# Attention recommender: residual product on four tiles, one bank for transposes and dense part, output weighing on Pool

**Profile.** One profiled execution on the slowest core, in us unless ns is written; L12 is line 12 of the kernel. 1 busy time (PEld: TensorE's weight loads), 2 busy tenths in 40 slices (PEclk: granted clock), 3 DMA queues, 4 the chain that ended last, 5 costly groups with the idle time before them and its releaser, 6 DMA issues.

```text
span 9068.9 us, 407058 instructions
## 1 busy us (share of the span) xinstructions
PE 7694.8 (85%) x175360; PEld 4974.0 (55%) x175360; DVE 5070.8 (56%) x9416; ACT 4197.5 (46%) x7427; POOL 3205.2 (35%) x3401
## 2 busy tenths in 40 slices
PE   5888888888888888888888888888888888888888
PEld 3555555555555555555555555555555555555555
DVE  4555555555555555555555555555555555555555
ACT  3444444444444444444444444444444444444444
POOL 6243342433423324334243242332433424334230
PEclk9999999999999999999999999999999999999999
DMA  4444444444445445445454444444444444444454
GB/s 99 103 113 106 110 114 103 112 106 109 113 100 115 108 105 116 104 107 113 103 114 112 105 113 101 112 110 106 113 106 112 111 105 113 106 109 112 102 115 91
DMA packets 741693, 981.23 MB, mean 108 GB/s; under 512 B 173610, under 2 KB 588599, under 8 KB 740151
## 3 DMA queue, kind: packets, MB, share of 16 engines
q1 hardware_dynamic: 412470, 737.70, 34.6%
q0 software_dynamic: 106496, 109.26, 5.9%
q10 hardware_dynamic: 221184, 109.08, 5.8%
HBM read 116.47 MB, written 0.07 MB: 13 GB/s over the span
## 4 chain that ended last, share of the span: by engine, by line
PE 75%; issue 7%; ACT 6%; DMA 4%; ACTq 4%; SPq 3%; POOL 1%; DVE 0%; POOLq 0%; DVEq 0%
PE qk_ps L315 14%; PE o_ps L368 13%; PE s_ps L382 12%; PE o_ps L345 11%; PE d_ps L416 8%; PE v_ps L333 8%; PE t_ps L355 3%; DMA k_bd<-qk_sb 3%; ACTq L494 3%; PE t_ps L396 3%; SPq L220 3%; ACT x L537 2%; ACT by_field L481 2%; ACT x L482 1%; ACT qk_sb L462 1%
## 5 line engine op out<-in xcount | busy, mean ns | idle before, releaser
L288 POOL DMA_INDIRECT rows<-in_table,idx_now x3328 | 3182.6, 956 | 1057.6 <-issue 990.4
L567 DVE TENSOR_REDUCE row_max<-s_ps 128x16 f32<-128x416 f32 x1536 | 908.7, 592 | 3686.3 <-PE s_ps L382 3629.9
L315 PE MATMUL qk_ps<-x,w_k 64*64 64x416 f32 x6144 | 1522.1, 571 | 1224.9 <-ACT x L537 938.7
L368 PEld LDWEIGHTS o_ps<-pt_bd,v_sb 128*32 128x32 f32 x49152 | 1138.5, 112 | 1124.5 <-issue 878.7
L462 ACT ACTIVATE qk_sb<-qk_ps 128x832 f32<-128x832 f32 x1536 | 1324.4, 862 | 683.0 <-PE qk_ps L318 625.6
L279 POOL TENSOR_TENSOR idx_now<-idx_in,offs_sb 128x52 int32<-128x52 int32 x64 | 21.1, 330 | 4540.6 <-DMA idx_in<-in_idx 4537.8
L455 ACT ACTIVATE e_sb<-e_sb 128x416 f32<-128x416 f32 x1536 | 848.1, 552 | 1513.9 <-DVE e_sb L569 1500.9
L318 PE MATMUL qk_ps<-x,w_q 64*64 64x416 f32 x6144 | 1529.7, 575 | 0.0
L368 PE MATMUL o_ps<-pt_bd,v_sb 128*32 128x104 f32 x49152 | 1501.3, 261 | 21.7 <-DMA pt_bd<-pt_sb 9.7
L333 PEld LDWEIGHTS v_ps<-w_v,x 64*64 64x64 f32 x49152 | 1150.8, 146 | 637.8 <-issue 631.4
L345 PE MATMUL o_ps<-x,w_r 64*64 64x416 f32 x6144 | 1488.8, 562 | 1.4 <-ACT x L537 1.0
(11 more groups left out here) (44 smaller groups left out, 3683.3 us busy)
## 6 DMA issues: line engine op xcount, KB each, us to landing
pt_bd<-pt_sb SPq DMA_DIRECT2D x3072, 128.0 KB
k_bd<-qk_sb SPq DMA_DIRECT2D x3072, 104.0 KB
x_dnn<-by_field ACTq DMA_DIRECT2D x256, 256.0 KB
rows<-in_table,idx_now POOLq DMA_INDIRECT x3328
x_dnn<-by_field ACTq DMA_DIRECT2D x256, 160.0 KB
x_all<-in_xt SPq DMA_DIRECT2D x64, 39.0 KB
idx_in<-in_idx SPq DMA_DIRECT2D x65, 26.0 KB, 3.1
w_emb<-in_w SPq DMA_DIRECT2D x2, 832.0 KB
```

The source lines that it names most:

```text
L288: pool.indirect_dma_start(out=rows[:, f, half], out_offset=None, in_=table, in_offset=bass.IndirectOffsetOnAxis(ap=idx_now[:, 2 * f + e:2 ...
L315: pe.matmul(qk_ps[halves[1 - e], 1, 0:COLS], w_k[half, l, :], src[half, c, :, 0:FIELDS], start=True, stop=True)
L368: last = pe.matmul(o_ps[quads[b], 0, g * QCOLS:(g + 1) * QCOLS], v_sb[u % VSLOTS][:, e, g, HD * h:HD * h + HD], pt_bd[u // 2 % 2][:, :, u ...
```

**Old kernel.**

| | before |
|---|---|
| median of three runs | 9071.03 us (9065.57 to 9110.9) |
| profiled execution | 9070.68 us, span 9068.9 us |
| mean granted TensorE clock | 0.944 |
| PE busy | 7694.8 us (85%) |
| VectorE busy | 5070.8 us (56%) |
| ACT busy | 4197.5 us (46%) |
| Pool busy | 3205.2 us (35%) |

**Reference program.**

```python
logit = relu(X @ lin_W + lin_b)                     # 16384 examples, 39 features
emb = emb_tables[arange(26), sparse_idx]            # 26 fields x 64, tables of 10000 rows
att = emb
for l in range(3):                                  # per layer; 2 heads of 32
    q, k, v = (heads(att @ w[l]) for w in (Wq, Wk, Wv))
    out = softmax(q @ k.T) @ v                      # 26 x 26 per example and head
    att = relu(unheads(out) + att @ Wres[l])
h = relu(concat([X[:, 26:], emb.reshape(B, -1)]) @ dnn_W1 + dnn_b1)
h = relu(h @ dnn_W2 + dnn_b2)                       # 1677 -> 256 -> 128
return sigmoid(logit + concat([att.reshape(B, -1), h]) @ out_W)
```

**Change tried.** The residual product of a chunk is cut into two sets of eight pairs, each with a bank of its own. The second set is written with its halves exchanged, so that four matmuls of 208 columns use all four 64x64 tiles; the attention output of that set is written likewise, and its pairs change halves in each layer. The bank for this comes from putting transposes, dense part and final sums into one, td_ps. The 26 matmuls of the output go: Pool multiplies each chunk of the last layer by the output weights (before the gathers of groups 4 to 6 and behind them), VectorE sums over the fields four slots later, and `pick` adds the partitions, with halves exchanged for the second set. ACT's copies of transposed groups stand behind the relu of the slot, the transfers into x_dnn go from ACT's queue to SyncE's, and each engine's loop carries a hint for its back edge.

```diff
-ATT_SLOT, FINAL_SLOT, SIGMOID_SLOT = 0, 8, 9
+WEIGH, FINAL_SLOT, SIGMOID_SLOT = 4, 8, 9
...
+EARLY_SLOT, LATE_SLOT = 15, 17
...
+WEIGH_BEFORE = {4: (0,), 5: (1, 2), 6: (3,)}
...
-        s_ps, o_ps, t_ps, d_ps = (banks(n) for n in ("s_ps", "o_ps", "t_ps", "d_ps"))
...
+        o_ps = banks("o_ps", SETS)
+
+        s_ps, td_ps = banks("s_ps"), banks("td_ps")
...
-            with eng.Fori(0, ITERATIONS - 1) as it:
+
+            with nc.Fori(0, ITERATIONS - 1, engines=bass.OrderedEngineSet([eng.engine]), hint_back_edge=True) as it:
...
+                i, there = turn(it, s, EARLY_SLOT, ahead=1)
+                if there:
+                    wait(sp, x0_ready, i * GROUPS + EARLY_TWINS // 2)
+                    sp.sem_inc(sp_cleared, 1)
+                    wait(sp, dnn_done, i)
+                    sp.sem_inc(sp_cleared, 1)
+                    for e, half in enumerate(halves):
+                        for t in range(2):
+                            sp.dma_start(x_dnn[halves[t], 0:EARLY_TWINS, e, :],
+                                          by_field[half, t:2 * EARLY_TWINS:2, :]).then_inc(early_loaded, 16)
+                i, there = turn(it, s, LATE_SLOT, ahead=1)
+                if there:
+                    wait(sp, x0_ready, (i + 1) * GROUPS)
+                    sp.sem_inc(sp_cleared, 1)
+                    for e, half in enumerate(halves):
+                        for t in range(2):
+                            sp.dma_start(x_dnn[halves[t], EARLY_TWINS:, e, :],
+                                          by_field[half, 2 * EARLY_TWINS + t::2, :]).then_inc(late_loaded, 16)
...
+            def weigh(it, c):
+                wait(pool, x_ready, it * UNITS + ((LAYERS - 1) * CHUNKS + c + 1))
+                pool.wait_ge(ow_att_loaded, 32)
+                wait(pool, att_done, it * CHUNKS + (c + 1))
+                pool.sem_inc(cleared, 1)
+                pool.tensor_tensor(weighed[c % 2][:, :, :], x[:, c, :, 0:FIELDS],
+                                   ow_att_sb[:, :].unsqueeze(1).to_broadcast([PE_ROWS, CHUNK, FIELDS]),
+                                   ALU.mult).then_inc(weighed_done, 1)
+                pool.wait_ge(weighed_done, it * CHUNKS + (c + 1))
+                pool.sem_inc(cleared, 1)
+
+            def gather(it, first, weighing):
...
+                    if weighing:
+                        for c in WEIGH_BEFORE.get(g, ()):
+                            weigh(it - 2, c)
...
+            gather(0, True, False)
+            gather(1, False, False)
+            with pool.Fori(2, ITERATIONS) as it:
+                gather(it, False, True)
+                for c in range(4, CHUNKS):
+                    weigh(it - 2, c)
+            for it in range(ITERATIONS - 2, ITERATIONS):
+                for c in range(CHUNKS):
+                    weigh(it, c)
...
-                    for half in halves:
-                        pe.matmul(o_ps[half, 0, 0:COLS], w_r[half, l, :], src[half, c, :, 0:FIELDS],
-                                  start=True, stop=False, skip_group_check=True)
-
-
-
-                i, there = turn(it, s, ATT_SLOT, ahead=-1)
-                if there:
-                    wait(pe, x_ready, (i + 1) * UNITS)
-                    pe.wait_ge(ow_att_ready, 2)
-                    for f in range(FIELDS):
-                        last = pe.matmul(t_ps[quads[f % 4], 0, 0:PAIRS], ow_att_sb[:, f, :],
-                                         x[:, :, :, f].rearrange("p c n -> p (c n)"),
-                                         start=f < 4, stop=f >= FIELDS - 4, skip_group_check=True)
-                    last.then_inc(att_done, 1)
+
+                    for t in range(SETS):
+                        for e, half in enumerate(halves):
+                            pe.matmul(o_ps[halves[e ^ t], t, 0:SCOLS], w_r[half, l, :], src[half, c, t * SET:(t + 1) * SET, 0:FIELDS],
+                                      start=True, stop=False, skip_group_check=True)
 
...
+                        t, at = divmod(g, QUADS // SETS)
                         for b in range(BLOCKS):
                             e, h = divmod(b, HEADS)
-                            last = pe.matmul(o_ps[quads[b], 0, g * QCOLS:(g + 1) * QCOLS],
+                            last = pe.matmul(o_ps[quads[b ^ (t * HEADS)], t, at * QCOLS:(at + 1) * QCOLS],
...
+                            wait(pe, h2_ready, i)
                         for f in fields:
-                            last = pe.transpose(t_ps[:, 0, (f % 4) * PAIRS:(f % 4 + 1) * PAIRS], rows[:, f, :], ident[:, :])
...
+                            wait(pe, x0_ready, (i + 1) * GROUPS)
...
+                    for t in range(SETS):
+                        pe.matmul(sum_ps.rearrange("p (c t n) -> p c t n", t=SETS, n=SET)[:, :, t, :], pick[:, t:t + 2],
+                                  att_sb[:, :].rearrange("p (c t n) -> p c t n", t=SETS, n=SET)[:, :, t, :],
+                                  start=False, stop=True, skip_group_check=True)
...
+                i, there = turn(it, s, SIGMOID_SLOT, ahead=-1)
+                if there:
+                    wait(act, final_done, i + 1)
+                    act.activation(lin[:, :], td_ps[0:2, 0, 3 * PAIRS:4 * PAIRS], ACT.Relu, bias=lb_sb[:, 0:1]).then_inc(lin_ready, 1)
+
+                i, u, n, there = unit(it, s)
+                if there:
+                    l, c = divmod(u, CHUNKS)
+                    wait(act, o_done, n + 1)
+
+                    if l == 0 and not (isinstance(i, int) and i == 0):
+                        wait(act, weighed_done, (i - 1) * CHUNKS + (c + 1))
+                    act.activation(x[:, c, :, 0:FIELDS].rearrange("p (t n) f -> p t n f", t=SETS),
+                                   o_ps[:, :, 0:SCOLS].rearrange("p t (n f) -> p t n f", f=FIELDS), ACT.Relu).then_inc(x_ready, 1)
...
-                i, there = turn(it, s, EMBED_SLOT + EARLY_TWINS // 2, ahead=1)
-                if there:
-                    wait(act, x0_ready, i * GROUPS + EARLY_TWINS // 2)
-                    act.sem_inc(act_cleared, 1)
-                    wait(act, dnn_done, i)
-                    act.sem_inc(act_cleared, 1)
-                    for e, half in enumerate(halves):
-                        for t in range(2):
-                            act.dma_start(x_dnn[halves[t], 0:EARLY_TWINS, e, :],
-                                          by_field[half, t:2 * EARLY_TWINS:2, :]).then_inc(early_loaded, 16)
-                i, there = turn(it, s, EMBED_SLOT + GROUPS, ahead=1)
-                if there:
-                    wait(act, x0_ready, (i + 1) * GROUPS)
-                    act.sem_inc(act_cleared, 1)
-                    for e, half in enumerate(halves):
-                        for t in range(2):
-                            act.dma_start(x_dnn[halves[t], EARLY_TWINS:, e, :],
-                                          by_field[half, 2 * EARLY_TWINS + t::2, :]).then_inc(late_loaded, 16)
...
-                i, u, n, there = unit(it, s)
-                if there:
-                    l, c = divmod(u, CHUNKS)
-                    wait(act, o_done, n + 1)
-                    act.activation(x[:, c, :, 0:FIELDS], o_ps[:, 0, 0:COLS].rearrange("p (n f) -> p n f", f=FIELDS), ACT.Relu).then_inc(x_ready, 1)
...
+                        act.activation(by_field[:, fields, :].rearrange("p f n -> p (f n)"), td_ps[:, 0, 0:wide], ACT.Copy)
...
+                i, u, n, there = unit(it, s - WEIGH)
+                if there and u >= (LAYERS - 1) * CHUNKS:
+                    c = u % CHUNKS
+                    wait(dve, weighed_done, i * CHUNKS + (c + 1))
+                    if c == 0:
+                        wait(dve, final_done, i)
+                    dve.tensor_reduce(att_sb[:, c * CHUNK:(c + 1) * CHUNK], weighed[c % 2][:, :, :], AX, ALU.add).then_inc(att_done, 1)
```

More of the change, by code:

```diff
@@ L21 @@
 QCOLS = 4 * FIELDS
+SETS = 2
+SET, SCOLS = CHUNK // SETS, COLS // SETS
 UNITS = LAYERS * CHUNKS
@@ L70, in interacting_attention_recommender @@
         b2_sb = sb("b2_sb", [PE_ROWS, 1])
-        ow_att_in = sb("ow_att_in", [PE_ROWS, FIELDS])
-        ow_att_sb = sb("ow_att_sb", [PE_ROWS, FIELDS, FP])
+        ow_att_sb = sb("ow_att_sb", [PE_ROWS, FIELDS])
+        weighed = [sb(f"weighed{i}", [PE_ROWS, CHUNK, FIELDS]) for i in range(2)]
         ow_dnn_sb = sb("ow_dnn_sb", [PE_ROWS, 2, 2])
@@ L75, in interacting_attention_recommender @@
         lb_sb = sb("lb_sb", [2, 1])
-        pick = sb("pick", [PE_ROWS, 2])
+        pick = sb("pick", [PE_ROWS, 3])
         ident = sb("ident", [PE_ROWS, PE_ROWS])
@@ L121, in interacting_attention_recommender @@
         ow_att_loaded = sem("ow_att_loaded")
-        ow_att_ready = sem("ow_att_ready")
         offs_loaded = sem("offs_loaded")
@@ L143, in interacting_attention_recommender @@
         x_ready = sem("x_ready")
-        att_done, att_ready = sem("att_done"), sem("att_ready")
+        weighed_done, att_done = sem("weighed_done"), sem("att_done")
         dnn_done = sem("dnn_done")
```

(84 more changed lines are left out.)

**Outcome.** Change in run time: -8.1%.

The changed kernel takes 8346.73 us (median of 4 runs, 8340.67 to 8375.92); the kernel before took 9081.63 us in the same four rounds. The ratio is 0.919, with a 95% interval of 0.916 to 0.923: 8.1% faster, 735 us or 11.5 us per turn. The prediction was 7220 us, 6800 to 7700.

What follows compares the result with a forecast made beforehand. The prediction took TensorE, by its work and its waits for ACT's relu, to set the 141.7 us turn. Savings of 35.4 us less added costs of 4 and 2.5 net 28.9: 112.8 x 64 = 7220 us, range 6800 to 7700.

Steps and rivals of the forecast that it cites:

- The relu behind the copies: Key projection (L315) waits 14.7 us per turn for ACT's relu; copies placed behind relu recover 13 us.
- 6 of the 8 us lost to the low clock: TensorE's granted clock, low after waiting stretches, costs about 8 us per turn; 6 us were to come back.
- Half the columns on four tiles: Residual product: holds its successor 0.40 us instead of 0.80 in each of 24 slots, saving 9.6 us per turn.
- The k_bd transfers, with less slack, and slot 8: Added cost of 2.5 us per turn: k_bd transfers with less slack, and slot 8, where lin stands ahead of relu.
- Transfers off ACT's queue, with the loop: Loop change and transfers taken off ACT's queue together save 2 us per turn.
- Pool's products come late: Products 1 to 4, between Pool's gathers, come after VectorE wants to sum them: an added 4 us per turn.
- 35.4 us of savings: Savings per turn: relu wait 13, clock 6, residual 9.6, removed output matmuls (L355) 4.8, loop and transfers 2.
- 6.5 us of other costs: Added costs per turn: Pool's late products 4 us, k_bd transfers and slot 8 2.5 us.

**Why the prediction was right in direction and wrong in size.**

The kernel became 8.1% faster, 9082 to 8347 us, and the main cause is the new place of ACT's relu, ahead of the copies of the transposed rows: that order put into the kernel before by itself took it from 9045 to 8464 us, 581 of the 735 us. The rest of the change took another 556 us off TensorE's busy time (7541.0 to 6984.7 us) and brought only some 118 us (8464 to 8347; 154 us by the two differences), because TensorE no longer sets the pace. Two other ways around the loop do: the key operand k_bd's way through ACT, SyncE and DMA, and Pool's chain of gathers and products.

Times per turn below are of one of the 64 passes of the loop, whose body has 24 slots; the prediction's terms are per turn too. The slots show where the rest went. Against the kernel with the order alone, the changed kernel takes 7.1 us per turn less in slots 11 to 16 and 4.6 less in slot 0, where the 26 output matmuls stood; it takes 4.6 more in slot 17, 5.2 more in slots 1 to 3 and 0.9 more in slots 9 and 10.

1. *The relu behind the copies costs 14.7 us per turn, of which 13 come back.* The wait was read rightly and fell from 938.7 to 49.8 us, but it did not come back whole, and this is a step that failed. With the order alone the kernel gained 9.1 us per turn, where the prediction counted 13 for the wait and 6 for the clock: TensorE's waits for k_bd and pt_bd rose by 406 us (53.1 to 308.9 and 9.7 to 160.3), 6.3 per turn. One part of the wait was also misread. The copies alone cost about 1.8 us in most of slots 10 to 16, but slot 14 lost 5.8 us, since ACT issued the x_dnn transfers (the dense part's input) ahead of the relu there. In the timeline of the kernel before:

```profile
5102.41 4.39 ACTq L494 DMA_DIRECT2D x_dnn<-by_field  x3
...
5107.60 0.96 PE L315 MATMUL qk_ps<-x,w_k 64*64 64x416 f32 x2 [6.02 <-ACT x L537]
```

2. *6 of the 8 us lost to the low clock come back.* They did not: the mean granted clock was 0.944 and is 0.942. The row that the prediction took for this (0.50 from 5066 to 5072 us) lies in slots 9 and 10, behind a wait at the loop's back edge and not behind one for the relu:

```profile
5062.70 0.92 PE L382 MATMUL s_ps<-k_bd,qk_sb 128*32 128x104 f32 x32
5067.33 0.96 PE L315 MATMUL qk_ps<-x,w_k 64*64 64x416 f32 x2 [3.71 <-issue]
```

By the clock's records the lower level (0.50 of full speed) cost 7.9 us per turn in the kernel before, half the time spent at it: 1.4 in slot 10 and 6.3 in slots 11 to 16, where the relu was waited for; so the size of the term was reasonable. With the order alone the cost was 4.3. In the changed kernel it is 7.6 again: 3.1 in slot 10, 2.3 in slots 17 and 18, 1.0 in slots 13 and 14, 1.0 in slots 1 to 4. The term assumed a TensorE without waits; they still stand in the kernel, only elsewhere. Not every wait was followed by a fall: in the changed kernel TensorE was busy 2.41 us of the 4.30 from 4111.10 to 4115.40 us, and the clock stayed at 1.00:

```profile
4111.10:4115.40 4.30, 2.41 (x93) 1.74 (x89) 2.10 (x4) 0.40 (x1) 3.27 (x4) 1.00 0.09 19
```

3. *Half the columns on four tiles save 0.40 us per slot, 9.6 per turn.* The size was nearly right: the residual held its successor 0.80 us and now 0.46, and its busy time fell by 610 us. That all of it lies on the path was wrong, and this is a step that failed. With the residual put back on two tiles, the changed kernel took 8382 us, 35 more. Slots 18 to 23 took 29.2 us in the kernel before and 29.7 in the changed one. The TensorE work of two such slots was some 9.3 us before (4.65 each in undisturbed slots) and is 8.6 now (4.3 each without the key transfers). But the key operand goes from VectorE's maximum over ACT's exponential and copy and SyncE's issues to the landing in 8 us where little else is on DMA, and the scores of two slots later need it; with the scores ahead of the maximum (0.92 us) that is 9 us per two slots, and 9.8 (29.4/3) in slots 18 to 23, where the gathers run, once Pool's products are out of the way. In the kernel before these slots took 9.7 per pair (29.2/3). Most of that was TensorE's own work, as it hardly waited for k_bd there, but the key operand's way stood right behind it, and less work on TensorE could not bring these slots below it.

4. *The k_bd transfers, with less slack, and slot 8 cost 2.5 us.* This is the term that was mis-sized most: TensorE waits 613.6 us for k_bd, 9.6 per turn (3.4 of them in slot 17), where it waited 53.1 us in all before. Slot 8 took 0.4 us more. With VectorE's sum over Pool's products moved two slots later and the k_bd transfers left out as well, the kernel took 7468.8 us, 643 less than with the later sum alone: 10 per turn, and slots 18 to 23 came to 26.6 us. The way stood in the timeline of the kernel before:

```profile
5003.93 0.86 ACT L462 ACTIVATE qk_sb<-qk_ps 128x832 f32<-128x832 f32 x1
5004.97 3.11 SPq L220 DMA_DIRECT2D k_bd<-qk_sb  x4
5010.35 1.13 PE L382 MATMUL s_ps<-k_bd,qk_sb 128*32 128x104 f32 x32
```

ACT's copy ended at 5004.79 us, and the scores that need it began at 5010.35, 5.6 us later, with issues until 5008.08 between. The prediction gave the transfers a lump instead of holding this way against the shorter pair of slots.

5. *Transfers off ACT's queue, with the loop, bring 2 us.* This took the issues (5 us for the first of two batches) from ACT but put 1.70 MB per turn ahead of k_bd and pt_bd on SyncE's queue: slot 17 went from 4.9 to 9.7 us, and without these transfers it was 4.9. With the order alone, where they were still on ACT's queue, slots 15 and 16 were the long ones: slots 14 to 17 took 26.5 us there, 24.2 in the changed kernel, and 19.2 in it without the transfers. So most of what these transfers cost moved with them. The move by itself was not tried. The Trainium skill's page "DMA: Bandwidth & Descriptors" says under "Rules for kernel authors" that spreading transfers over issuing engines adds no bandwidth, since all use the same 16 engines, and only saves issue time. The trace agrees: the DMA share stood at 1.04 in the stretch in which the key operand was late. At the loop's edge nothing was gained: TensorE's idle time in issue there, 3.4 us per turn before (216.3 us in all), is 3.9 (148.7 us at the key projection and 99.0 at the value projection behind it).

6. *Pool's products come late, 4 us.* The mechanism was right: from Pool's first instruction of a turn in slot 10 to the end of the product that VectorE waits for in slot 0 there are 75 us of gathers and five products, and slots 1 to 3 went from 13.9 to 19.1 us. So the 4.6 us that slot 0 gave without its 26 matmuls were paid back at once. With VectorE's sum two slots later the kernel took 8112 us, 235 less (3.7 per turn). The estimate stood close, but as a sum beside the others. It is a second floor: taking the x_dnn transfers out alone gave 33 us, taking them out together with the later sum 515, where the later sum alone gave 235. So what the shorter slot 17 saved was waited for Pool at the end of its chain.

The wrong step, then, is the addition. 35.4 us of savings were summed as if TensorE's list were the path, and only 6.5 us of other costs set against them; 11.5 came of the 28.9 that were left. Behind TensorE stood two ways of nearly the same length.

Open: what the hint at the loop's back edge does (it was not tried by itself); how the rest of the gain divides among residual, output products and the transfers' place, as each alone is covered by the two floors; and which part of the key operand's way binds. ACT runs the exponential ahead of the key copy, and the copy ahead of the exponential was not tried.

**What to carry to other kernels.**

Before savings on the busiest engine are summed, follow the next longest way around the loop, from the last consumer back to itself over every engine and transfer, and compare it with the period that the savings would leave: where it is longer, that is the bound. Removing a wait can pay without less work anywhere (the order of one engine's instructions gave 581 us here), up to the next bound (940 us of waiting were in reach); removing work behind a second bound pays little (35 us for 519 us less busy time in the residual). And a transfer or product that is moved to a less busy engine has to be held against what that engine's queue still has to finish by then: its share of busy time (45% for Pool here) tells nothing of it.

**What the runs showed of the hardware.**

- A product on Pool costs its gathers more than its own 1098 ns. The next gather starts 0.97 us behind it instead of 0.30. In between the kernel has Pool wait for the product's own completion, and what of the 0.97 us this takes was not measured:

```profile
4079.84 1.10 POOL L304 TENSOR_TENSOR weighed<-x,ow_att_sb 128x416 f32<-128x416 f32 x1
4081.91 0.98 POOL L329 DMA_INDIRECT rows<-in_table,idx_now  x1 [0.97 <-POOL weighed L304]
4083.20 0.94 POOL L329 DMA_INDIRECT rows<-in_table,idx_now  x1 [0.30 <-issue]
```

- The same shape of product takes VectorE 594 ns in the kernel before and Pool 1098 ns, 1.85 times as long. The Trainium skill's page "GPSIMD Engine Reference", section "Elementwise — side-by-side cycle accounting", gives a measured ratio of 1.96 for a longer operation, which this comes near.
- With the residual cut into matmuls of half the columns on all four tiles, its successor started 0.46 us behind it instead of 0.80: 0.34 us of the 0.40 that half the time would be.
- VectorE's product of the same shape (p_sb) takes 594 ns in the kernel before and with the order alone, and 618 to 664 ns in the runs with Pool's products (637 in the changed kernel), while its maximum stays at 588 to 592 ns and its subtraction at 591. Which access they meet at was not tried.
